# Patch attention without its loop: VectorE turns the out sums, GpSimd adds the output bias

**Profiler page.** One profiled execution on the slowest core, in us unless ns is written; L12 is line 12 of the kernel. 1 busy time (PEld: TensorE's weight loads), 2 busy tenths in 40 slices (PEclk: granted clock), 3 DMA queues, 4 the chain that ended last, 5 costly groups with the idle time before them and its releaser, 6 DMA issues. The chain is left out here.

```text
span 1177.6 us, 24577 instructions
## 1 busy us (share of the span) xinstructions
PE 906.2 (77%) x8536; PEld 599.8 (51%) x8537; DVE 743.7 (63%) x2437; ACT 584.4 (50%) x1429; POOL 522.0 (44%) x434
## 2 busy tenths in 40 slices
PE   2788824358899896979799999986095588885997
PEld 2333312236666664746466666655095345554564
DVE  1566668548787864764588788847113488884343
ACT  1566616428787772422777777640074343431110
POOL 2011014856666651020355555532665289894111
PEclk8899965559999997989999999985598599997999
DMA  4000000040000002091000000000112000001000
GB/s 109 1 1 1 1 10 1 1 147 2 2 2 0 1 1 63 1 217 37 19 17 15 11 11 11 2 2 1 60 58 64 9 1 1 0 2 52 10 10 18
DMA packets 41325, 28.67 MB, mean 24 GB/s; under 512 B 11265, under 2 KB 36882, under 8 KB 41218
## 3 DMA queue, kind: packets, MB, share of 16 engines
q1 hardware_dynamic: 39970, 24.70, 7.9%
q0 software_dynamic: 1248, 2.59, 0.7%
HBM read 22.09 MB, written 5.19 MB: 23 GB/s over the span
## 5 line engine op out<-in xcount | busy, mean ns | idle before, releaser
L2914 POOL TENSOR_TENSOR l2a_probs<-l2a_probs,l2a_inverse 128x1024 f32<-128x1024 f32 x64 | 121.2, 1894 | 101.5 <-DVE l2a_inverse L3049 101.5
L3024 ACT ACTIVATE l2a_probs<-l2a_masked,l2a_minus_max 128x256 f32<-128x256 f32 x256 | 126.9, 497 | 37.5 <-DVE l2a_minus_max L3071 37.0
L2403 POOL TENSOR_TENSOR l1a_probs<-l1a_probs,l1a_minus_max 128x512 f32<-128x512 f32 x96 | 97.6, 1040 | 58.1 <-DVE l1a_minus_max L2692 58.1
L2692 DVE CUSTOM_DVE_ANT_0 l1a_probs<-l1a_scores,l1a_mask 128x256 f32<-128x256 f32 x256 | 91.8, 420 | 14.0 <-PE l1a_scores L2478 9.8
L2971 PE MATMUL l2a_scores_even<-l2a_kT,l2a_qT 64*128 64x256 f32 x256 | 72.6, 403 | 8.8 <-DVE l2a_minus_max L3071 7.7
L568 ACT ACTIVATE l0a_probs<-l0a_scores 128x1024 f32<-128x1024 f32 x64 | 62.3, 1021 | 32.5 <-PE l0a_scores L479 32.5
L3057 DVE STREAM_TRANSPOSE l2a_probsT<-l2a_probs 128x1024 f32<-128x1024 f32 x64 | 77.8, 1216 | 0.9 <-POOL l2a_probs L2914 0.9
L1632 POOL TENSOR_TENSOR l3a_probs<-l3a_probs,l3a_inverse 128x1024 f32<-128x1024 f32 x32 | 75.5, 2359 | 0.1
L2971 PE MATMUL l2a_scores_odd<-l2a_kT,l2a_qT 64*128 64x256 f32 x256 | 72.6, 404 | 0.0
L2953 PE MATMUL l2a_out_sums<-l2a_probsT,l2a_values 32*64 32x256 f32 x2048 | 68.7, 406 | 5.0 <-DVE l2a_probsT L3057 5.0
L3071 DVE CUSTOM_DVE_ANT_0 l2a_masked<-l2a_scores_odd,l2a_mask 128x256 f32<-128x256 f32 x128 | 48.7, 417 | 35.0 <-PE l2a_scores_odd L2971 24.8
(11 more groups left out here) (365 smaller groups left out, 2237.9 us busy)
## 6 DMA issues: line engine op xcount, KB each, us to landing
route_w<-in_L_ffn_w SPq DMA_DIRECT2D x1, 2048.0 KB, 15.2
route_w<-in_L_ffn_w SPq DMA_DIRECT2D x4, 512.0 KB, 9.5
l2a_mask<-in_mask_BxSxS_ff SPq DMA_DIRECT2D x8, 256.0 KB, 2.7
route_slots_in<-route_zeros SPq DMA_DIRECT2D x1, 1472.0 KB, 9.4
expertw_w_gate<-in_L_ffn_w SPq DMA_DIRECT2D x1, 1408.0 KB, 6.3
expertw_w_up<-in_L_ffn_w SPq DMA_DIRECT2D x1, 1408.0 KB, 9.5
l2r_rows<-route_slots_in SPq DMA_DIRECT2D x5, 264.0 KB, 3.9
expertw_w_down<-in_L_ffn_w SPq DMA_DIRECT2D x2, 512.0 KB, 10.7
```

The costliest lines, as they stand in the source:

```text
L2403: pool.tensor_tensor(rows, rows, minus_max[:, r % 2, 2 * s:2 * s + 2].unsqueeze(2).to_broadcast([P, 2, S]), ALU.subtract).then_inc(lowered, 1)
L2692: last = dve.tensor_tensor_reduce(out=probs[:, r % 2, j, i, :], in0=scores[:, j, i, :], in1=mask[:, par, q, :], scale=-1.0, scalar=LARGEST ...
L2914: pool.tensor_tensor(buf, buf, inverse[:, u % 4, :].unsqueeze(2).to_broadcast([P, G, S]), ALU.mult).then_inc(scaled, 1)
L3024: last = act.activation(probs[:, u % 4, j, :], masked[:, u % 2, j, :], ACT.Exp, scale=-1.0, bias=minus_max[:, u % 2, j:j + 1], accum_out=s ...
```

**Timings so far.**

- median of three runs (lowest to highest): 1173.54 us (1170.56 to 1173.73)
- the profiled execution: its time, its span: 1179.47 us, 1177.6 us
- patch attention in the span: from about 241 to 451 us
- busy in 325 to 350 us: PE, DVE, ACT, POOL: 22.54, 20.57, 19.14, 15.14 of 25 us, clock 1.00
- transposes of out sums (L2451), PE: 64, 10.7 us in all
- bias matmuls of the result (L2466), PE: 32, 8.3 us in all
- transposes of the mixed heads (L2458), PE: 16, 3.5 us in all
- copies of out sums (L2616), ACT: 16, 9.6 us in all
- reciprocal (L2709), product (L2714), DVE: 254 and 291 ns each
- add of the bank to x (L2730), DVE, 128x256: 410 ns each

**Computes.**

```python
x = x + _L1_xattn_ref(_layernorm(x), ctx, mask, wq, wk, wv, wo, bq, bk, bv, bo)

q = (queries @ wq.T + bq).reshape(b, s, h, dh)
k = (patches @ wk.T + bk).reshape(b, p, h, dh)
v = (patches @ wv.T + bv).reshape(b, p, h, dh)
scores = einsum('bqhd,bkhd->bhqk', q, k) * scale
scores = where(arange(p)[None, None, :] > cumsum(mask, axis=1)[:, :, None], finfo.min, scores)
attn = softmax(scores, axis=-1)
out = einsum('bhqk,bkhd->bqhd', attn, v).reshape(b, s, d)
return out @ wo.T + bo
```

**Change tried.** After a query tile's value products, VectorE transposes the out sums itself in 32x32 blocks, from PSUM to SBUF; a head and its denominator lie within one block of 32. Division and the turn of the mixed heads, again in 32x32 blocks, then take place in SBUF, and the projection reads the result. The output bias is spread over 128 partitions once and GpSimd adds it to the rows of x. The side bank has four uses a batch in place of seven. The copy of the batch's context (`ctx_now`) falls away, and all eight batches are written out.

```diff
@@ gpsimd
+            def add_bias(b):
+                if b == 0:
+                    pool.wait_ge(bias_set, 3)
+                pool.wait_ge(normed, QT * (b + 1))
+                rows = sh.x_all[:, b * QT:(b + 1) * QT, :]
+                pool.tensor_tensor(rows, rows, bias_all[:, :].unsqueeze(1).to_broadcast([P, QT, D]), ALU.add).then_inc(biased, 1)
-                    if r == 0 and more:
-                        pool.wait_ge(side_filled, 3 if first else fills(b - 1, 3) + 1)
-                        pool.tensor_copy(ctx_now[:, :], sh.ctxT[:, bass.ds((b + 1) * S, S)]).then_inc(ctx_ready, 1)
+                    if r == 0:
+                        add_bias(b)
@@ tensor
-            def fill_sums(b, q, n):
-                pe.wait_ge(out_copied, QT * b + q + 1)
-                pe.wait_ge(side_copied, n)
-                for g in range(G):
-                    last = pe.transpose(side[:, P * g:P * (g + 1)], outT[:, q, g, :], sh.ident[:, :])
-                last.then_inc(side_filled, 1)
-            def fill_mixed(b, n):
...
             def fill_result(b, n):
+                pe.wait_ge(mixed_turned, b + 1)
                 pe.wait_ge(side_copied, n)
                 for q in range(QT):
-                    pe.matmul(side[:, D * q:D * (q + 1)], mixedT[:, P * q:P * (q + 1)], pw.wT[:, 3, :], start=True, stop=False)
-                    last = pe.matmul(side[:, D * q:D * (q + 1)], sh.ones[0:1, :], bias_out[:, :], start=False, stop=True)
+                    last = pe.matmul(side[:, D * q:D * (q + 1)], mixedT[:, P * q:P * (q + 1)], pw.wT[:, 3, :], start=True, stop=True)
                 last.then_inc(side_filled, 1)
@@ scalar
-            def copy_out(b, par, r):
...
-                act.activation(outT[:, q, :, :], out_sums[:, :, :], ACT.Copy).then_inc(out_copied, 1)
@@ vector
-            def take_sums(b, q, n):
...
+            def turn_sums(b, q):
+                dve.wait_ge(summed, 2 * ROUNDS * b + 4 * (q + 1))
+                dve.transpose(out_blocks[:, q, :, :, :].rearrange("p s c w -> p (s c w)"),
+                              out_sums[:, :, :].rearrange("p s q -> p (s q)")).then_inc(out_turned, 1)
+            def divide(b, q):
+                dve.wait_ge(out_turned, QT * b + q + 1)
+                dve.reciprocal(inverse[:, q, :, :], out_blocks[:, q, :, :, DH]).then_inc(inverted, 1)
                 dve.wait_ge(inverted, QT * b + q + 1)
+                dve.tensor_tensor(mixed[:, q, :, :, :].rearrange("p c s d -> p s c d"), out_blocks[:, q, :, :, 0:DH],
+                                  inverse[:, q, :, :].unsqueeze(3).to_broadcast([P, G, P // W, DH]), ALU.mult).then_inc(mixed_ready, 1)
+            def turn_mixed(b):
+                dve.wait_ge(mixed_ready, QT * (b + 1))
+                dve.transpose(mixedT[:, :], mixed[:, :, :, :, :].rearrange("p q c s d -> p (q c s d)")).then_inc(mixed_turned, 1)
             def one(b, par, first, more=True, second=True):
                 for r in range(ROUNDS):
                     row_max(b, par, r, first, 0)
                     if r == 0 and not first:
-                        take_sums(b - 1, 0, fills(b, 0, last))
-                    if r == 3 and not first:
-                        copy_mixed(fills(b, 5, last))
+                        divide(b - 1, 0)
+                    if r == 2 and not first:
+                        divide(b - 1, 1)
+                        turn_mixed(b - 1)
                     row_max(b, par, r, first, 1)
-                    if r == 2 and not first:
-                        take_sums(b - 1, 1, fills(b, 4, last))
                     behind(copy_turned, b, par, r, 1, first)
+                    if r == 1 and not first:
+                        turn_sums(b - 1, 1)
+                    if r == 3:
+                        turn_sums(b, 0)
                     if r == 1 and more:
                         write_mask(b + 1, 1 - par)
@@ all engines
-            with eng.Fori(1, NB // 2 - 1) as pair:
-                one(pair * 2, 0, False)
-                one(pair * 2 + 1, 1, False)
...
+            for b in range(NB):
+                one(b, b % 2, b == 0, b + 1 < NB, b + 2 < NB)
```

More of the change, by code:

```diff
@@ L2323, in phase_patch_attention @@
         xnT = ph.sbuf("xnT", [P, S])
-        ctx_now = ph.sbuf("ctx_now", [P, S])
+        bias_all = ph.sbuf("bias_all", [P, D])
         qT = ph.sbuf("qT", [P, 2, S])
@@ L2332, in phase_patch_attention @@
         probsT = ph.sbuf("probsT", [P, 2, SUB, 2, QT, P])
-        outT = ph.sbuf("outT", [P, QT, G, P])
-        inverse = ph.sbuf("inverse", [P, QT, H])
-        mixed = ph.sbuf("mixed", [P, QT, H, DH])
+        out_blocks = ph.sbuf("out_blocks", [P, QT, G, P // W, W])
+        inverse = ph.sbuf("inverse", [P, QT, G, P // W])
+        mixed = ph.sbuf("mixed", [P, QT, P // W, G, DH])
         mixedT = ph.sbuf("mixedT", [P, S])
@@ L2341, in phase_patch_attention, with fills @@
         (tiles_set, ones_set, bias_set, bias_summed, stats_done, moments_done, rstd_done, normed,
-         ctx_ready, mask_ready, side_filled, side_copied, scored, max_ready, exp_done, turned_done, act_copied,
-         dve_copied, summed, out_copied, inverted, mixed_ready, round_begun, keys_masked,
+         biased, mask_ready, side_filled, side_copied, scored, max_ready, exp_done, turned_done, act_copied,
+         dve_copied, summed, out_turned, inverted, mixed_ready, mixed_turned, round_begun, keys_masked,
          lowered) = [ph.sem(n) for n in (
              "tiles_set", "ones_set", "bias_set", "bias_summed", "stats_done", "moments_done",
-             "rstd_done", "normed", "ctx_ready", "mask_ready", "side_filled", "side_copied", "scored", "max_ready",
-             "exp_done", "turned_done", "act_copied", "dve_copied", "summed", "out_copied", "inverted",
-             "mixed_ready", "round_begun", "keys_masked", "lowered")]
+             "rstd_done", "normed", "biased", "mask_ready", "side_filled", "side_copied", "scored", "max_ready",
+             "exp_done", "turned_done", "act_copied", "dve_copied", "summed", "out_turned", "inverted",
+             "mixed_ready", "mixed_turned", "round_begun", "keys_masked", "lowered")]
         block = ctx.enter_context(nc.Block())
[L2351 to L2355, removed]
+        ROWS, KEYS, VALUES, RESULT = range(4)
+        def fills(b, place):
+            if b == 0:
+                return 3 + place
+            return 4 * b + 2 + (place if b < NB - 1 else 0)
         def behind(work, b, par, r, lag, first, *args):
@@ L2362, in behind, with batches @@
                 work(b - 1, 1 - par, ROUNDS + r - lag, *args)
-        def batches(eng, one):
-            one(0, 0, True)
-            one(1, 1, False)
-            with eng.Fori(1, NB // 2 - 1) as pair:
-                one(pair * 2, 0, False)
-                one(pair * 2 + 1, 1, False)
-            one(NB - 2, 0, False, True, False)
-            one(NB - 1, 1, False, False, False)
+        def batches(one):
+            for b in range(NB):
+                one(b, b % 2, b == 0, b + 1 < NB, b + 2 < NB)
         def head_of(c, i, j):
@@ L2382, in _ @@
             clear_retired(pool, sh)
-            pool.tensor_copy(ctx_now[:, :], sh.ctxT[:, 0:S]).then_inc(ctx_ready, 1)
             pool_rstd(pool, sh, moments, moments_done, rstd_done, 0)
@@ L2416, in one @@
                     if r == 1 and more:
-                        mask_keys(b + 1, 1 - par, fills(b, 2))
+                        mask_keys(b + 1, 1 - par, fills(b, KEYS))
             mask_keys(0, 0, 1)
             pool_rstd(pool, sh, moments, moments_done, rstd_done, 1)
-            batches(pool, one)
+            batches(one)
         @block.tensor
@@ L2434, in fill_queries_keys @@
             def fill_queries_keys(b, n):
-                pe.wait_ge(ctx_ready, b + 1)
                 pe.wait_ge(side_copied, n)
                 pe.matmul(side[:, 0:S], pw.wT[:, 0, :], xnT[:, :], start=True, stop=True)
-                pe.matmul(side[:, S:2 * S], pw.wT[:, 1, :], ctx_now[:, :], start=True, stop=True).then_inc(side_filled, 1)
+                pe.matmul(side[:, S:2 * S], pw.wT[:, 1, :], sh.ctxT[:, S * b:S * (b + 1)], start=True, stop=True).then_inc(side_filled, 1)
             def fill_values(b, n):
@@ L2442, in fill_values, with fill_result @@
                 for t in range(QT):
-                    last = pe.matmul(side[:, D * t:D * (t + 1)], ctx_now[:, P * t:P * (t + 1)], pw.wT[:, 2, :], start=True, stop=True)
+                    last = pe.matmul(side[:, D * t:D * (t + 1)], sh.ctxT[:, S * b + P * t:S * b + P * (t + 1)], pw.wT[:, 2, :], start=True, stop=True)
                 last.then_inc(side_filled, 1)
-            def fill_sums(b, q, n):
-                pe.wait_ge(out_copied, QT * b + q + 1)
-                pe.wait_ge(side_copied, n)
-                for g in range(G):
-                    last = pe.transpose(side[:, P * g:P * (g + 1)], outT[:, q, g, :], sh.ident[:, :])
-                last.then_inc(side_filled, 1)
-            def fill_mixed(b, n):
```

(82 more changed lines are left out.)

**Outcome.** Slower: a run takes 1.3% more time than it did.

The changed kernel takes 1188.33 us (median of 4 executions, 1185.83 to 1190.63) against 1173.63 us: a ratio of 1.0127, 95% interval 1.0102 to 1.0153, so about 15 us slower. In the two profiled executions the patch attention grew from 209.3 to 221.8 us (from the start of its first instruction on a tile of its own to the start of its last).

A forecast was written before the change was run, and what follows sets the result against it. No single engine bounds the phase; TensorE and VectorE take turns. Five middle batches lose 3 us; the last two batches gain 2, the end 4, loop edges 2: -5 us, so 1168.5 us, between 1159 and 1179.

The forecast's parts named there:

- the division's product: Inside round 2's maxima: the division was priced at 0.25 and 0.29 us, within about 1.1 us of delay to the next scores.
- strongest way to slower: Division and turn, wholly in SBUF, stall behind GpSimd's subtraction, 1 us twice a batch: about 1182 us; slower overall had 0.19.
- 1.3 us a batch from round 3: TensorE's removed transposes and bias matmuls, 1.4 us, shorten round 3, where VectorE waited 1.56 us; 1.3 us taken as gain.
- VectorE's added work: Turns and division in middle batches delay next scores about 1.1 us, next batch's maxima 0.5, round 1 0.35: 1.95 lost.
- The last two batches: At the phase's last two batches VectorE has less added work, so they gain about 2 us together.
- The end: From last out sums to x about 3 us instead of 6.2, and one side fill less saves 0.8: together 4 us.
- The loop's edges: Edges of the batch loop give back an estimated 2 us.

**Why the prediction was wrong.**

The prediction was 1168.5 us, 5 us faster; measured were 1188.3 us, 15 us slower, outside its range of 1159 to 1179. Two of its steps failed: it priced the division's product (the out sums times their inverted denominators) at the 0.29 us that it had taken before the change, and it let round 3 hand on the work saved on TensorE at the clock of before.

**The main cause: the change moved both operands of the division's product into SBUF, and there it waits for GpSimd.** With one operand in PSUM the product took 291 or 292 ns in each of 16 cases, also 0.12 us behind the start of a GpSimd subtraction of 1.04 us. With both in SBUF it took 1066 to 1070 ns in 14 of 16, ending just after the subtraction did, while the subtraction kept its 1.04 us; in the other two GpSimd was idle, and it took 292 ns. The 0.78 us more stand twice a batch in VectorE's row of maxima, for which the next scores wait. With the division moved to where GpSimd is idle, the product took 292 ns and the kernel 1175.0 us instead of 1188.3; with the division in place and GpSimd held until it was done, 1174.4. The Trainium skill, "SBUF — State Buffer", section "Who interferes with whom", says that a VectorE instruction with two SBUF inputs contends with a GpSimd instruction that reads SBUF, and that the one issued second is blocked until the first is done; the 1.07 us against 0.29 agree. (The change altered the order of the operand's elements along with its place; no run here parts the two.) The prediction named this as its strongest way to slower, worked out 1182 us for it, and took the undisturbed 0.29 us for the likeliest case. That was the wrong choice. The trace of before showed VectorE held in this kernel: its two mask instructions took 2.25 us beside GpSimd's 1.94 us of work on the keys, and 0.61 us at the start of the phase, where GpSimd was idle:

```profile
242.16 0.61 DVE L2673 TENSOR_SCALAR l1a_mask<-key_index,last_patch 128x256 f32<-128x256 f32 x2
```

And the division stood right where the subtraction begins.

**The second cause, not foreseen: TensorE's clock.** The prediction took 1.3 us a batch from round 3, because TensorE had 1.4 us less to do there. The work went, but round 3 of a middle batch became longer, 7.17 us for 6.57. In batch 3, after a wait of 4.14 us for VectorE's maxima (1.36 before), the four score matmuls took 2.09 us for 1.14; the mean granted clock of the round was 0.62 where it had been 1.00. Its levels are 1.2 and 2.4 GHz, so the round began at the lower. With matmuls of no use in that wait, round 3 took 4.62 us where it ran at the full clock, and the kernel 1176.7 us. So the gain of the lighter round, at an equal clock, is 6.47 to 4.62 in batch 3, 1.85 us, even more than forecast (1.5 of it is TensorE's busy time, 6.07 to 4.58); it was lost to the clock. The Trainium skill, "TensorE: Matmul & The Clock Gate", section "Part 1: The HAM clock gate", says that the lower clock is the default, that activity releases it, and that this gate knows no level between the two. The scores at 2.09 and 1.14 us agree. The step that failed is to count the work cut in round 3 as time won at the old clock, although the added work of VectorE lengthened TensorE's wait just ahead of it.

**The two causes make the whole loss.** With the division moved to where GpSimd is idle and TensorE kept at work by unused matmuls the kernel took 1165.8 us, 0.9925 of the kernel before (0.9893 to 0.9957), and the phase 200.7 us against 209.3 before and 221.8 after the change. They hang together: freeing the product also cut TensorE's wait from 4.14 to 3.35 us in batch 3, and round 3 from 7.17 to 6.49 in the mean, 2.7 us over the four middle batches. This is why moving the division saved 13.0 us of the phase and not just 14 times 0.78, or 10.9.

**The other terms.**
- VectorE's added work: forecast was 1.45 us more in round 2 and 0.5 in round 0, with turns of 0.6 and 0.3 us. The turns took 0.71 and 0.45. With the division moved out of the stall, round 2 was 1.2 us longer in the mean of batches 2 to 5 (8.22 for 7.06), and round 0 took 5.08 us for 5.14: the terms were somewhat too large, not too small.
- The last two batches were to gain about 2 us. Batch 6 lost 2.8 (24.77 for 21.95) and rounds 0 to 2 of batch 7 lost 2.0 (16.11 for 14.14), mostly by the same two causes: with both taken away batch 6 took 21.70 and those rounds of batch 7 14.51 us. That is 36.2 us for 36.1 before, so the forecast gain isn't there even then.
- The end was to gain 4 us, with 3 us from the last out sums to x. That path took 3.1 us for 6.2; from the last scores to the phase's end it was 13.0 for 20.2 us, a gain of 7.2 that holds round 3 of the last batch too. The path was foreseen rightly, and the gain was larger than forecast.
- The loop's edges were to give back 2 us. In the kernel before, round 3 of batches 1, 3 and 5, just ahead of the loop's edges, took 6.47 us each, no more than between them (6.78 and 6.54 in batches 2 and 4), so there was nothing to give back; the estimate had no row behind it.
- GpSimd's addition of the bias had no price. It took 0.73 us in round 0 of batch 3, and GpSimd then stood still for 2.40 us until VectorE's maxima came, so it delayed nothing there.

Added up from the starts of the scores, the phase got shorter by 0.4 us ahead of the first scores, longer by 0.6 in batch 0, 2.1 in batch 1, 12.6 in batches 2 to 5, 2.8 in batch 6 and 2.0 in batch 7, and shorter by 7.2 at the end: 12.5 us.

**What to carry to other kernels.**

Before an operand of a VectorE instruction is moved from PSUM to SBUF, look at what GpSimd does at that moment: the same product of 0.29 us became one of 1.07 in the row of work that the next scores wait for, and a change of place, or a wait on GpSimd's side, gave it back. When work is taken from TensorE while another engine's row gets longer, read the granted clock of the round behind the wait, since the work that is left may run at half the clock; here 4.6 us of work took 7.2.

**What the runs showed that was not expected.**

- Making GpSimd wait for the division cost nothing that shows in the time: the kernel was as fast as with the division moved (1174.4 and 1175.0 us).
- VectorE's normalisation of the rows (`xn`) also took longer beside GpSimd: in round 3 of batch 3 1.24 us beside a subtraction after the change, and 0.66 us before it, where the subtraction ended soon. It didn't count, since VectorE then still waited 0.63 us for the scores.
- Matmuls that nobody uses made the kernel faster by about 12 us (1176.7 for 1188.3). The clock is not sure even so: with the wait cut to between 1.97 and 2.33 us it fell in the course of round 3 in two of four middle batches (waits of 1.98 us), and round 3 then took 6.2 us instead of 4.62. What decides this between nearly equal waits stays open. The ten executions of that kernel lie between 1174.3 and 1186.1 us: the four above 1182 have a mean granted clock of 0.878 to 0.881, the other six 0.890 to 0.902. Which rounds differed in them, no trace shows.
- VectorE's turn in 32x32 blocks costs more than its share of columns: 1216 ns for 1024, 706 for 512 (from PSUM), 445 for 256.
